# The first phase's projections in halves of 256 tokens, values first, the fourth unit's weights in the last token buffer

**Profile.** One profiled execution on the slowest core, in us unless ns is written; L12 is line 12 of the kernel. 1 busy time (PEld: TensorE's weight loads), 2 busy tenths in 40 slices (PEclk: granted clock), 3 DMA queues, 4 the chain that ended last, 5 costly groups with the idle time before them and its releaser, 6 DMA issues.

```text
span 3035.3 us, 54590 instructions; the slowest of 8 cores (3004.1 to 3035.3 us)
## 1 busy us (share of the span) xinstructions
PE 2866.2 (94%) x13952; PEld 1325.4 (44%) x13952; DVE 1562.1 (51%) x3138; ACT 1266.2 (42%) x2133; POOL 221.6 (7%) x278
## 2 busy tenths in 40 slices
PE   4899999999999999999999999989999999999996
PEld 2444444444444444444444444434443443444442
DVE  5746666666666656656656666633323124113214
ACT  4735555555555555555555555523311111111111
POOL 4600000000000000000000000000000000000000
PEclk7999999999999999999999999999999999999997
DMA  9634443434434434434322221554479669656854
GB/s 264 223 79 79 72 77 74 81 69 79 77 69 77 76 67 77 79 70 81 64 43 51 52 44 36 158 173 165 172 233 236 209 198 253 221 190 190 240 185 128
DMA packets 107147, 380.16 MB, mean 125 GB/s; under 512 B 16112, under 2 KB 53104, under 8 KB 78448
## 3 DMA queue, kind: packets, MB, share of 16 engines
q1 hardware_dynamic: 85072, 253.93, 26.9%
q0 software_dynamic: 19488, 118.55, 21.3%
q10 hardware_dynamic: 2304, 4.20, 0.5%
HBM read 390.28 MB, written 83.89 MB: 156 GB/s over the span
## 4 chain that ended last, share of the span: by engine, by line
PE 78%; DMA 11%; DVE 5%; issue 3%; ACT 2%; DVEq 0%; SPq 0%; POOL 0%; ACTq 0%; POOLq 0%
PE ps L369 39%; PE ps L443 22%; PE ps L398 7%; PE ps L414 7%; DMA out<-HT 7%; DMA XF<-x 2%; DMA W<-wos 1%; DMA SWP<-QT 1%; PE ps L425 1%; ACT E L615 1%; PE ps L458 1%; DVE AO L788 1%; DVE ACC L780 1%; DVE E L759 1%; DVE BST L910 0%
## 5 line engine op out<-in xcount | busy, mean ns | idle before, releaser
L369 PE MATMUL ps<-XT,W 128*128 128x512 bf16 x6144 | 1545.8, 381 | 5.5 <-DVE VV L730 5.5
L615 ACT ACTIVATE E<-ps,CV 128x512 bf16<-128x512 f32 (+3 forms) x1280 | 791.5, 621 | 863.6 <-PE ps L398 532.1
L443 PE MATMUL ps<-AOT,W 128*128 128x512 bf16 x4096 | 939.8, 383 | 27.7 <-DMA W<-wos 18.9
L369 PEld LDWEIGHTS ps<-XT,W 128*128 128x128 bf16 x6144 | 594.6, 98 | 646.4 <-issue 14.9
L780 DVE TENSOR_TENSOR ACC<-ACC,E 128x512 f32<-128x512 f32 (+3 forms) x1024 | 617.9, 603 | 498.7 <-ACT E L615 431.2
L443 PEld LDWEIGHTS ps<-AOT,W 128*128 128x128 bf16 x4096 | 398.6, 99 | 516.3 <-issue 60.2
L398 PE MATMUL ps<-QT,KT 128*128 128x512 bf16 (+3 forms) x1280 | 444.4, 347 | 15.0 <-DVE QT L749 15.0
L414 PE MATMUL ps<-E,VV 128*128 128x512 bf16 (+3 forms) x1280 | 444.7, 347 | 1.9 <-ACT RI L622 1.6
L636 ACT ACTIVATE HB<-HT 128x512 bf16<-128x512 f32 x128 | 80.6, 629 | 699.1 <-DVE HT L795 699.1
L795 DVE TENSOR_TENSOR HT<-ps,HT 128x512 f32<-128x512 f32 x128 | 88.1, 688 | 361.4 <-PE ps L443 358.8
L759 DVE TENSOR_TENSOR E<-E,TRI 128x128 bf16<-128x128 bf16 x512 | 114.0, 223 | 172.2 <-ACT E L615 164.9
(11 more groups left out here) (79 smaller groups left out, 1149.8 us busy)
## 6 DMA issues: line engine op xcount, KB each, us to landing
W<-wos SPq DMA_DIRECT2D x128, 1024.0 KB, 5.2
W<-w POOLq DMA_DIRECT2D x48, 1024.0 KB, 10.5
XF<-x SPq DMA_DIRECT2D x32, 1024.0 KB, 8.9
wos<-wo POOLq DMA_DIRECT2D x64, 512.0 KB, 6.1
HT<-xt POOLq DMA_DIRECT2D x128, 256.0 KB, 5.4
out<-HT SPq DMA_DIRECT2D x112, 256.0 KB, 9.4
SWP<-QT SPq DMA_DIRECT2D x256, 64.0 KB, 2.0
aos<-AO SPq DMA_DIRECT2D x128, 128.0 KB, 2.1
```

The lines of the kernel that those rows point to most:

```text
L369: ins = nc.tensor.matmul(PS[p % 2][:, 0:512], W[wb][:, c * 128:(c + 1) * 128], x_tokens(g, c), start=(c == 0), stop=(c == 31))
L443: ins = nc.tensor.matmul(PS[p % 2][:, 0:512], W[wb][:, c * 128:(c + 1) * 128], AOT[q % 2][:, c * 512:(c + 1) * 512], start=(c == 0), stop= ...
L615: nc.scalar.activation(E[n % 6][:, off:512], PS[SBANK[n]][:, off:512], AF.Exp, bias=CV[:, 2:3], scale=SCL).then_inc(s_exp, 1)
```

**Starting point.**

| | us |
|---|---|
| median of 3 runs | 3056.85 (3027.03 to 3484.22) |
| the profiled execution's own time | 3036.97 |
| its span, slowest core (core 2) | 3035.3 |
| spans of the eight cores | 3004.1 to 3035.3 |
| PE busy | 2866.2 (94%) |
| DVE busy | 1562.1 (51%) |
| ACT busy | 1266.2 (42%) |

**Task.**

```python
h = x + attention(layernorm(x)) @ Wo     # 32 query heads, 8 key/value heads of 128
#   q, k, v = xn @ Wq, xn @ Wk, xn @ Wv; q, k rotated by position (rope)
#   attention is causal, softmax(q k / sqrt(128)) v
n = layernorm(h)
gates = softmax over the 2 largest of n @ Wr.T        # 4 experts
out = h + sum_e gates[e] * 4 * (n @ A[e].T) @ B[e]    # rank 16
```

**Modification.**

- The first three units are V, K, Q. They are projected in halves of 256 tokens (24 of them, `p` 0 to 23), 12 matmuls of 256 columns behind each batch of transposes from the third tile on; the last half comes behind the last tile.
- Their results leave PSUM in halves on ScalarE, and the copies of values and tokens on VectorE change places.
- The first three units' loads are issued with tiles 0, 1 and 2 instead of 1, 2 and 4. The fourth unit's weights go to WX, in the token buffer of the last tile, once that tile is normalised; the units behind it use the two buffers in the opposite order, and so do those of the output projection.
- Of the eight first rotations four stay ahead of the ticks; the other four stand in the slots 8 to 52, one step every four slots.

```diff
-UNITS = [("K", 0), ("V", 0), ("Q", 0), ("Q", 1), ...
+UNITS = [("V", 0), ("K", 0), ("Q", 0), ("Q", 1), ...
 def pu_of(u, g):
-    return 3 * g + u if u < 3 else 12 + 4 * (u - 3) + g
+    return 6 * g + 3 + u if u < 3 else 24 + 4 * (u - 3) + g
...
+    WX = at("WX", 4096, BF16, R + 40 * KB)
...
     def w_buf(u):
-        return u if u < 3 else (u - 3) % 2
+        return u if u < 3 else u % 2
...
+        def bank_free(p):
+            if p >= 2:
+                e.wait_ge(s_ev, p - 1)
+                if p - 2 in V_OF:
+                    e.wait_ge(s_vte, V_OF[p - 2] + 1)
+
+        def first_projection(hp, pos):
+            g, half = divmod(hp, 2)
+            u, c = divmod(pos, 32)
+            p = 3 * hp + u
+            if c == 0:
+                e.wait_ge(s_w[u], 16)
+                e.wait_ge(s_tea, 2 * (2 * hp + 2))
+                e.wait_ge(s_ted, 2 * (2 * hp + 2))
+                bank_free(p)
+            if g < 3:
+                o = g * 16384 + c * 512 + 256 * half
+                tokens = XT[:, o:o + 256]
+            else:
+                tokens = XT[:, 49152:65536].rearrange("p (t c q) -> p t c q", c=32, q=128)[
+                    :, 2 * half:2 * half + 2, c:c + 1, :]
+            ins = nc.tensor.matmul(PS[p % 2][:, 0:256], W[u][:, c * 128:(c + 1) * 128],
+                                   tokens, start=(c == 0), stop=(c == 31))
+            if c == 31:
+                ins.then_inc(s_proj, 1)
...
-        def first_phase(g, pos):
-            projection(pos // 32, g, pos % 32)
-            if pos == 64 + 20:
-                turn_values(g)
+        def first_phase(hp, pos):
+            first_projection(hp, pos)
+            if hp % 2 == 1 and pos == 52:
+                turn_values(hp // 2)
...
         for t in range(16):
             for b in range(4):
                 transposes(t, b)
-                if t >= 4:
-                    for k in range(6):
-                        first_phase(t // 4 - 1, (t % 4) * 24 + b * 6 + k)
+                if t >= 2:
+                    for k in range(12):
+                        first_phase(t // 2 - 1, (t % 2) * 48 + b * 12 + k)
         for pos in range(96):
-            first_phase(3, pos)
+            first_phase(7, pos)
...
+        def evacuate_half(p):
+            hp, u = divmod(p, 3)
+            g, half = divmod(hp, 2)
+            cols = slice(256 * half, 256 * half + 256)
+            e.wait_ge(s_proj, p + 1)
+            if u == 0:
+                if g >= 2 and half == 0:
+                    e.wait_ge(s_vt, g - 1)
+                dst = VTS[g % 2][:, cols]
+            else:
+                dst = qk_place(p)[:, cols]
+            nc.scalar.activation(dst, PS[p % 2][:, 0:256], AF.Identity).then_inc(s_ev, 1)
...
                 place_tokens(t - 1)
-            if t > 5 and (t - 1) % 4 > 0:
-                evacuate(3 * ((t - 1) // 4 - 1) + (t - 1) % 4 - 1)
+            if t >= 3 and t % 2 == 1:
+                evacuate_half(3 * ((t - 3) // 2))
+            if t >= 4 and t % 2 == 0:
+                evacuate_half(3 * ((t - 4) // 2) + 1)
             if t < 16:
                 normalise(t)
-        for p in range(9, 12):
-            evacuate(p)
+            if t >= 4 and t % 2 == 0:
+                evacuate_half(3 * ((t - 4) // 2) + 2)
+        for p in range(21, 24):
+            evacuate_half(p)
...
-                if t % 4 == 1 and t > 1:
-                    if t >= 9:
-                        values_out_of_psum(t // 4 - 2)
+                if t % 2 == 1 and t > 1:
                     place_tokens(t - 2)
...
-            if t > 1 and t % 4 != 1:
+            if t > 1 and t % 2 == 0:
                 place_tokens(t - 2)
+            if t >= 6 and t % 4 == 2:
+                values_out_of_psum((t - 6) // 4)
...
         place_tokens(15)
-        values_out_of_psum(2)
-        for r in range(6):
-            for part in range(3):
-                rotate(r, part)
         values_out_of_psum(3)
-        for r in range(6, 8):
+        for r in range(4):
             for part in range(3):
                 rotate(r, part)
...
+            if 8 <= slot < 56 and slot % 4 == 0:
+                rotate(4 + (slot - 8) // 12, (slot - 8) // 4 % 3)
...
         def load_weights(u):
             wb = w_buf(u)
-            if u >= 5:
+            if u >= 6:
                 e.wait_ge(s_proj, pu_of(u - 2, 3) + 1)
                 swapped(u - 2, 3)
-            elif u >= 3:
-                e.wait_ge(s_proj, pu_of(u - 3, 3) + 1)
+            elif u >= 4:
+                e.wait_ge(s_proj, pu_of(u - 4, 3) + 1)
             e.dma_start(W[wb][:, :], w_d[u]).then_inc(s_w[wb], 16)
+
+        def load_unit_3():
+            e.wait_ge(s_na, 48)
+            e.wait_ge(s_nb, 32)
+            e.dma_start(WX[:, :], w_d[3]).then_inc(s_wx, 16)
...
             e.wait_ge(s_rstd, t + 1)
+            if t < 3:
+                load_weights(t)
...
-            if t in (1, 2, 4):
-                load_weights((1, 2, 4).index(t))
-        for u in range(3, NU):
+        load_unit_3()
+        for u in range(4, NU):
             load_weights(u)
```

More of the change, by code:

```diff
@@ L20 @@
 NHT = 36
-UNITS = [("K", 0), ("V", 0), ("Q", 0), ("Q", 1), ("K", 1), ("Q", 2), ("Q", 3), ("V", 1)]
+UNITS = [("V", 0), ("K", 0), ("Q", 0), ("Q", 1), ("K", 1), ("Q", 2), ("Q", 3), ("V", 1)]
 for kv in range(1, 8):
@@ L38, in pu_of @@
 def pu_of(u, g):
-    return 3 * g + u if u < 3 else 12 + 4 * (u - 3) + g
-PU = [None] * (4 * NU)
+    return 6 * g + 3 + u if u < 3 else 24 + 4 * (u - 3) + g
+PX = 24 + 4 * (NU - 3)
+PU = [None] * PX
 for u in range(NU):
@@ L46 @@
         PU[pu_of(u, g)] = (u, g)
-ROPE_PU = [p for p, (u, g) in enumerate(PU) if UNITS[u][0] != "V"]
+        if u < 3:
+            PU[pu_of(u, g) - 3] = (u, g)
+ROPE_PU = [p for p, (u, g) in enumerate(PU) if UNITS[u][0] != "V" and p == pu_of(u, g)]
 ROPE_OF = {p: r for r, p in enumerate(ROPE_PU)}
-V_PU = [p for p, (u, g) in enumerate(PU) if UNITS[u][0] == "V"]
+V_PU = [p for p, (u, g) in enumerate(PU) if UNITS[u][0] == "V" and p == pu_of(u, g)]
 V_OF = {p: v for v, p in enumerate(V_PU)}
 def end_slot(p):
-    return (p - 12) * 32 + 31 if p >= 12 else -1
+    return (p - 24) * 32 + 31 if p >= 24 else -1
 TILES = [(h, g) for h in range(30) for g in range(4)]
@@ L140, in wo_buf @@
 def wo_buf(o):
-    return (o + 1) % 2 if o < 32 else (o + 1) % 4
+    return o % 2 if o < 32 else o % 4
 WO_USE = [sum(1 for q in range(o + 1) if wo_buf(q) == wo_buf(o)) for o in range(128)]
@@ L259, in build_program @@
     s_w = [sem(f"s_w{i}") for i in range(3)]
+    s_wx = sem("s_wx")
     s_proj = sem("s_proj")
@@ L321, in w_buf @@
     def w_buf(u):
-        return u if u < 3 else (u - 3) % 2
+        return u if u < 3 else u % 2
     def w_count(u):
-        return 1 if u < 3 else (u - 3) // 2 + 2
+        return 1 if u < 3 else (u - 4) // 2 + 2
     def qk_place(p):
@@ L355, in transposes @@
             ins.then_inc(s_tr, 1)
+        def bank_free(p):
[22 more added lines that the diff above has]
+                ins.then_inc(s_proj, 1)
         def projection(u, g, c):
             p = pu_of(u, g)
-            wb = w_buf(u)
+            w = WX if u == 3 else W[w_buf(u)]
             if c == 0:
[L361 to L369, removed]
+                if u == 3:
+                    e.wait_ge(s_wx, 16)
+                else:
+                    e.wait_ge(s_w[w_buf(u)], 16 * w_count(u))
+                bank_free(p)
+            ins = nc.tensor.matmul(PS[p % 2][:, 0:512], w[:, c * 128:(c + 1) * 128],
                                    x_tokens(g, c), start=(c == 0), stop=(c == 31))
@@ L430, in output_projection @@
             o = 32 * q + j
-            p = 192 + o
+            p = PX + o
             wb = wo_buf(o)
@@ L511, in tensor_program @@
                 transposes(t, b)
-                if t >= 4:
-                    for k in range(6):
-                        first_phase(t // 4 - 1, (t % 4) * 24 + b * 6 + k)
+                if t >= 2:
+                    for k in range(12):
+                        first_phase(t // 2 - 1, (t % 2) * 48 + b * 12 + k)
         for pos in range(96):
-            first_phase(3, pos)
+            first_phase(7, pos)
         for slot in range(SLOTS_QKV):
-            p = 12 + slot // 32
+            p = 24 + slot // 32
             u, g = PU[p]
             projection(u, g, slot % 32)
-            if slot % 32 == 12 and p - 1 in V_OF and p > 12:
+            if slot % 32 == 12 and p - 1 in V_OF and p > 24:
                 turn_values(V_OF[p - 1])
@@ L698, in scalar_program @@
                 if slot < SLOTS_QKV:
-                    evacuate(12 + slot // 32)
+                    evacuate(24 + slot // 32)
                 else:
@@ L791, in residual @@
         def residual(o):
-            e.wait_ge(s_proj, 192 + o + 1)
+            e.wait_ge(s_proj, PX + o + 1)
             e.wait_ge(s_xt[o % 4], 16 * (o // 4 + 1))
             slot = HT[o % NHT]
-            nc.vector.tensor_tensor(slot[:, :], PS[(192 + o) % 2][:, 0:512], slot[:, :],
```

(11 more changed lines are left out.)

**Predicted.** Bound by token loads, from about 80 us by TensorE, VectorE and ScalarE nearly equally, after 200 us by TensorE (94% busy). Fourth unit 16 us sooner, 5 us stalled: net 11 us, 3034 us, range 3010 to 3062.

**Effect.** Slower: a run takes 0.62% more time than it did.

The changed kernel takes 3059.99 us (median of 20 runs, 3038.34 to 3550.82) against 3044.14 us for the kernel before (20 runs): ratio 1.0062, 95% interval 1.0032 to 1.0092, about 19 us slower. The time is that of the slowest core. The ratios and means leave out slow runs, in which the cores of a die had a lower granted clock, or which took over 1.5% longer than the kernel's fastest.

A forecast was written before the change was run, and what follows sets the result against it.

The forecast's parts named there:

- The tail is 16 us shorter: Behind the last tokens: last matmuls 10.3 us instead of 20.6, no 5.5 us wait for values' copy; fourth unit 16 us sooner.
- 256 columns at half the price of 512, weight load hidden: Last group's projections on TensorE: 96 half-width matmuls take 10.3 us, not 20.6, each weight load hiding behind 256 columns.
- The rival at 0.15 us each: First three units: 256-column matmuls pay for weight loads, 33 us more, values' copy behind next statistics: 3065 us; no separate chance.
- The same bytes arrive, and it only fills some of that idle time: Early tiles: TensorE's 52.5 us of waits for normalised tokens stay, partly filled by projections two tiles sooner.
- 5 us given back at the first masks: Start of fourth unit: four rotations end near 186 us, TensorE wants the first masked tile near 181: 5 us stalled.
- Nothing later changes: All behind the start of the kernel stays as it was; the net 11 us, 0.4%, comes at the start.

**Why the prediction was wrong.**

The forecast was 11 us faster, 3034 us, in a range up to 3062. The change is 0.62% (about 19 us) slower, and the direction was missed; that the measured 3060 us lies in the range is luck, as the range was wide only for the level, which was left open by 20 us.

**The main cause.** Most of the loss came late, in the output projection: it took 1016.6 us instead of 1005.0, with TensorE's waits for its weights at 22.0 us instead of 13.1, and what follows it took 4.6 us more (means over eight cores, one trace of each kernel). And there was no gain left to set against it. The last transpose of tokens started 8.1 us later (170.3 us instead of 162.2), the way from there to the fourth unit was 17.6 us shorter (12.1 instead of 29.7), and the way from there to attention's first division was 12.3 us longer (30.3 instead of 18.0). So that division came 2.8 us later, where the forecast had 11 us sooner.

The late part comes with the halves of 256 tokens as they are staged here: in the five kernels that have them, two neighbouring cores were both over 3045 us in 38 of 200 pairs, in the four without in 3 of 132. It isn't the order of the weight buffers (put back alone: ratio still 1.0064), nor the earlier first loads (added alone to the kernel before: 1.0004). With the matmuls made narrower alone, pairs were rare (2 of 36) and the output projection took 1002.8 us, but the ratio was 1.0036 (1.0004 to 1.0068), so some part of the loss may be theirs. By which way a first phase of other timing makes neighbours slow together 1.8 ms later was not found, and stays open.

**The tail is 16 us shorter: right.** Half the last group's work and no wait for the values' copy were priced at 16 us. On core 2 the fourth unit starts 12.1 us after the last transpose of tokens (169.5 to 181.6), where it had been 28.1 (165.0 to 193.1): 16.0. The mean over the cores is 17.6.

**256 columns at half the price of 512, weight load hidden: right.** 182 such matmuls in a row took 20.16 us, 0.111 each, against 0.215 for 512 columns. The rival at 0.15 us each, which was to make the change slower, fell: the measured 3060 us is near its 3065, but not by its mechanism. (The other half of that rival, a values' copy behind the next tile's statistics, does show in the trace, but as a wait of VectorE for TensorE: below.) The Trainium skill, TensorE: Matmul & The Clock Gate, Back-to-back issue gap, gives columns/2.4 + 2.5 ns as the gap of single matmuls, an estimate of 109 ns for 256 and 216 ns for 512 columns; the trace agrees with both, while the 131 ns it gives for 512 columns in a stream is under the 215 ns measured here, and the measurement decides.

**"The same bytes arrive, and it only fills some of that idle time" (TensorE's, with projections two tiles sooner): wrong; this is the step that failed first.** The forecast left the last tile's time where it was, by this sentence. The last transpose of tokens came at 170.3 us instead of 162.2, and TensorE still waited 51.7 us for normalised tokens on core 2 (52.5 before). TensorE's idle time in the early tiles was free, the time between the four batches of one tile's transposes was not. The transposes of the fourth tile, 3.85 us in one piece when only the earlier loads are added to the kernel before, are spread among groups of 12 projections, VectorE's copies of that tile wait 3.1 and 1.1 us for them, and the sixth tile's statistics, behind these copies in VectorE's order, begin at 65.6 us instead of 60.5. A values' copy that waits 2.6 us for turned values stands in the same way inside the next tile's. The loads themselves cost 1.5 us (added alone: last transpose at 163.7). Which of these waits makes up how much of the other 6.6 us wasn't separated: the copies of tokens in the old order at four tiles changed 0.5 us, and no run kept the halves but put them behind a tile's last batch. So this cause is read from the traces, not shown by an edit.

**5 us given back at the first masks: right in kind, too small.** The forecast had four rotations ahead of the first mask, with one swap of 8.9 us, ending near 186 us. They ended at 198.2 us (mean over the cores; 183.4 in the kernel before), and TensorE waited 7.8 to 12.0 us by core; on the slowest core one swap took 20.1 us. From the fourth unit to the first division 12.3 us were given back, not 5. The first score came 6.6 us sooner than before, the first product with values 0.4. The shortened units free their buffers faster: on core 0 three weight loads are issued, at 170.4, 178.9 and 182.6 us, where the kernel before issued two, at 169.2 and 176.1. With the last two of the three held back until the swaps had landed, the first product came at 189.8 us instead of 198.8, so it is these loads that stretch the swaps. Holding them only moved the wait to a later rotation, 9.1 us at 219 us on core 4, and the output projection started 1.4 us sooner. The Trainium skill, DMA: Bandwidth & Descriptors, Queues, rings and completion order, says that each engine takes packets in turn from the queues with work; a 64 KB swap beside a load of 2 MB (1 MB as written) fits that, though no run here counted its packets.

**"Nothing later changes": wrong, and it is the larger miss.** The forecast took all that follows the first masks as fixed. Between the first division (209.9 us) and the output projection that held: 1758.8 us before and 1758.1 after. It did not hold for the output projection (11.6 us longer), where the profile before showed DMA engines 66% busy (slowest core, 1975 to 2970 us) and TensorE waiting 18.9 us for weights there. A stretch that waits for transfers already isn't fixed.

**What to carry to other kernels.**

Idle time of one engine is free to fill only if what others wait for from it doesn't come later: work put between the parts of a batch delays the engine whose in-order queue waits for that batch. To put it behind the batch instead is the next thing to try; no run here did. A gain at one stage's end is worth what the next stage's inputs allow; here small swaps beside 2 MB weight loads set that end, and holding the loads only moved the collision. When a stage waits for transfers already and neighbouring cores slow together in it, compare it by mean over cores and over runs before and after, even where its code is the same, and take the kernel before from the same chip and the same series of runs: it had mean spans of 3012.3 us on one chip and 3019.1 to 3023.6 us on another.

**What was not expected of the hardware.**

Neighbouring cores slow together in the output projection: 40.7 and 40.0 us of waits for weights on cores 0 and 1 in one trace, 41.6 and 44.8 on cores 2 and 3 in another, at 4.5 to 22.7 us on the other cores of these two. Which pair is hit changes from run to run, and how often depends on the kernel (38 of 200 pairs against 3 of 132), though the instructions of that stretch are the same. Late tokens early on hardly mattered in the kernel before: with the first weight loads issued earlier, the fourth tile's statistics were 14 us late and the eighth's 0.8 us (core 2).
